# Graph network and expert layers on one core: gate of the group before placed between the halves of a first-layer product, and GpSimd's work, two drains and one transpose reordered

**Profiler page.** The page is one execution under the profiler, slowest core; times in us unless marked ns, Lnnn a source line. Parts: engine busy times, 40 slices in busy tenths (PEclk is TensorE's granted clock), DMA queues, the critical chain, the costliest instruction groups (busy, mean ns, idle before and its releaser), DMA issues. The chain is left out here.

```text
span 429.5 us, 7416 instructions
## 1 busy us (share of the span) xinstructions
PE 395.8 (92%) x2596; PEld 353.0 (82%) x2596; DVE 321.8 (75%) x1096; ACT 216.8 (50%) x424; POOL 211.4 (49%) x199
## 2 busy tenths in 40 slices
PE   6999999999999999999999979899999999999900
PEld 6988888888888887888888858798999898999900
DVE  5488897797788788788887664576987877878750
ACT  3444554544545455444454524365757566575710
POOL 2111434543553553452343140437788488886775
PEclk9899999999999999999999996899999999999975
DMA  7951153323423413312210132104222122320001
GB/s 221 348 196 30 57 180 110 106 87 106 132 66 100 146 52 103 94 44 80 61 51 20 53 105 58 36 3 130 70 77 52 37 72 46 90 65 29 8 14 37
DMA packets 50196, 36.23 MB, mean 84 GB/s; under 512 B 4644, under 2 KB 44554, under 8 KB 50160
## 3 DMA queue, kind: packets, MB, share of 16 engines
q1 hardware_dynamic: 39216, 25.98, 20.5%
q0 software_dynamic: 4608, 6.64, 4.9%
q10 hardware_dynamic: 6336, 3.15, 2.5%
HBM read 19.52 MB, written 19.17 MB: 90 GB/s over the span
## 5 line engine op out<-in xcount | busy, mean ns | idle before, releaser
L420 POOL DMA_INDIRECT out<-y,res_row x80 | 100.2, 1252 | 33.4 <-issue 26.7
L373 POOL DMA_INDIRECT slots<-row,slot_no x64 | 65.4, 1022 | 94.7 <-DVE slot_no L727 50.1
L512 ACT ACTIVATE hid<-bank,b_t 128x512 f32<-128x512 f32 (+1 forms) x100 | 57.5, 606 | 44.2 <-PE bank L895 43.5
L1070 PE MATMUL bank<-w_sb,hid 128*128 128x128 f32 x640 | 75.3, 275 | 0.0
L1070 PEld LDWEIGHTS bank<-w_sb,hid 128*128 128x128 f32 x640 | 73.3, 192 | 0.0
L469 ACT ACTIVATE h_h<-bank 128x512 fp32r<-128x512 f32 x64 | 38.3, 598 | 57.9 <-PE bank L895 57.9
L346 POOL TENSOR_TENSOR rstd<-ve,minus_half 128x4 f32<-128x4 f32 x16 | 16.6, 1036 | 79.7 <-DVE ve L607 79.7
L891 PE MATMUL bank<-ah_h,gw_h 128*128 128x512 f32 x128 | 53.1, 415 | 0.3 <-DVE h_l L638 0.3
L895 PE MATMUL bank<-ah_l,gw_h 128*128 128x512 f32 x128 | 51.6, 403 | 0.0
L892 PE MATMUL bank<-ah_h,gw_l 128*128 128x512 f32 x128 | 50.2, 392 | 0.0
L638 DVE SCALAR_TENSOR_TENSOR h_l<-bank,h_h 128x512 fp32r<-128x512 f32 x64 | 43.5, 683 | 1.8 <-ACT h_h L469 1.4
(11 more groups left out here) (121 smaller groups left out, 862.4 us busy)
## 6 DMA issues: line engine op xcount, KB each, us to landing
slots<-no_row SPq DMA_DIRECT2D x4, 1320.0 KB, 8.1
row<-in_x SPq DMA_DIRECT2D x16, 256.0 KB, 3.1
out<-row SPq DMA_DIRECT2D x16, 256.0 KB, 3.4
taken<-slots SPq DMA_DIRECT2D x15, 264.0 KB, 3.0
xin<-in_x ACTq DMA_DIRECT2D x12, 256.0 KB, 2.8
w_in<-in_L_ffn_w SPq DMA_DIRECT2D x8, 256.0 KB, 4.1
w_sb<-in_L_ffn_w SPq DMA_DIRECT2D x8, 256.0 KB, 4.5
taken<-slots SPq DMA_DIRECT2D x10, 132.0 KB, 3.1
```

What stands on the lines that cost most here:

```text
L373: nc.gpsimd.indirect_dma_start(out=slots, out_offset=bass.IndirectOffsetOnAxis(slot_no[g % 2][:, j:j + 1], 0), in_=row[g % 2][:, j, :], in ...
L420: nc.gpsimd.indirect_dma_start(out=out_rows, out_offset=bass.IndirectOffsetOnAxis(res_row[n % YR][:, t:t + 1], 0), in_=y[n % YR][:, t, :], ...
L512: nc.scalar.activation(hid[:, k, cols], ps_h[k][:, cols], ACT.Relu, bias=b1_t[:, e * FC + k:e * FC + k + 1]).then_inc(hid_set, 1)
L1070: op = mm(ps_y[n % 2][:, t * P:(t + 1) * P], hid[:, k, t * P:(t + 1) * P], w2_sb[:, e, k, :], start=k == 0 and t == 0, stop=k == FC - 1 an ...
```

**Old kernel.**

| what | value |
|---|---|
| measured, median of 3 | 428.79 us (428.56 to 429.76) |
| the profiled execution | 431.26 us, span 429.5 us |
| busy share of PE, DVE, ACT, GpSimd | 92%, 75%, 50%, 49% |
| 181 to 241 us (four steps of the first stage): PE busy | 60.0 of 60.0 us |
| 240 to 260, 260 to 280, 280 to 300 us: PE busy of 20 us | 16.64, 18.26, 19.01 us |
| the same stretches, granted clock of TensorE | 0.99, 0.76, 1.00 |
| GpSimd's last indirect DMA is issued at | 424.73 us |

**Computes.**

```python
h = relu(einsum('nm,bmh->bnh', adj * adj, layernorm(x) @ W1))      # 128 -> 256
h = relu(einsum('nm,bmh->bnh', adj * adj, h @ W2))                 # 256 -> 512
x = x + einsum('nm,bmh->bnh', adj * adj, h @ W3)                   # 512 -> 128
# experts: T = 8192 tokens of 128, E = 8, C = 1280 places each
t = layernorm(x).reshape(T, 128)
probs = softmax(t @ gate_w + gate_b); idx = argmax(probs); prb = max(probs)
pos = number of earlier tokens with the same idx; kept = pos < C
buf[idx, pos] = t
y = relu(buf @ w1 + b1) @ w2 + b2                                   # 128 -> 512 -> 128
x = x + nan_to_num(y[idx, min(pos, C - 1)] * (prb * kept))
```

**Patch.** On TensorE, in the steps before the last, the four transposes of the gate (gate_t) move from behind layer B of the next group to between its two halves, the gate's logits from behind the first half of layer E to straight behind layer B, and the counts from behind layer C's first chunk to the middle of layer E. In the last step gate_t moves from before layer E to behind its first two chunks. ScalarE's copies follow the order of gate_t. On GpSimd w1_low moves from behind the scatter to behind power2, one step later; the scatter of group 14 moves behind power2 of group 15, and the two drains after result blocks 6 and 13 become one after block 10. SyncE issues the first block's load (load_taken(0)) ahead of the last row load. The transpose of the biases b1 moves from behind layer A of group 0 to behind layer A of group 1.

```diff
@@ sync, group(g) @@
                         sp.wait_ge(scattered[(g + 1) % 2], 16 * GB * uses(g - 1))
+                    if g == NG - BACK:
+                        sp.wait_ge(scattered[(g - 2) % 2], 16 * GB * uses(g - 2))
+                        load_taken(0)
                     load_row(g + 1)
-                if g == NG - BACK:
-                    sp.wait_ge(scattered[(g - 2) % 2], 16 * GB * uses(g - 2))
-                    for n in range(HEADS):
-                        load_taken(n)
+                    if g == NG - BACK:
+                        for n in range(1, HEADS):
+                            load_taken(n)
@@ gpsimd, step(i) @@
                 if i > 0:
                     power2(i - 1)
+                if 3 <= i < 3 + E:
+                    w1_low(i - 3)
                 if i + 3 < NG:
                     power1(i + 3)
                 if i in (8, 12):
                     nc.gpsimd.drain()
-                if i > 0:
-                    if i - 1 == NG - BACK:
-                        heads_loaded()
+                if 0 < i < NG - 1:
                     scatter(i - 1)
-                if 2 <= i < 2 + E:
-                    w1_low(i - 2)
...
             power2(NG - 1)
+            heads_loaded()
+            scatter(NG - 2)
             scatter(NG - 1)
...
             for n in range(NB):
                 results(n)
-                if n in (6, 13):
+                if n == 10:
                     nc.gpsimd.drain()
@@ scalar, step(i) @@
                 if not last:
-                    layer_b(i + 1)
+                    layer_b(i + 1, range(1))
                 if not first:
                     gate_t(i - 1)
+                if not last:
+                    layer_b(i + 1, range(1, 2))
@@ tensor @@
             layer_a(0)
-            pe.wait_ge(small_in, 48)
-            nc.tensor.transpose(ps_s[:, 0:E * FC], b1_in[:, :], ident[0:E * FC, 0:E * FC]).then_inc(b1_done, 1)
             keep_clock(ps_e, 4)
...
             layer_a(1)
+            pe.wait_ge(small_in, 48)
+            nc.tensor.transpose(ps_s[:, 0:E * FC], b1_in[:, :], ident[0:E * FC, 0:E * FC]).then_inc(b1_done, 1)
@@ tensor, step(i), behind layer_d(i, 3) @@
-                if not last:
-                    layer_b(i + 1)
-                if not first:
-                    gate_t(i - 1, last)
-                layer_e(i, range(J2 // 2))
-                if last:
+                if last:
+                    layer_e(i, range(2))
+                    gate_t(i - 1, last)
+                    layer_e(i, range(2, 3))
                     pe.wait_ge(xn2_t_set, i)
                     transposes(0)
-                if not first:
                     gate_logits(i - 1)
-                layer_e(i, range(J2 // 2, J2))
-                if not last:
-                    layer_c(i + 1, range(J1 - 1))
-                if last:
+                    layer_e(i, range(3, J2))
                     hidden(0, 0)
                     layer_e_turned(i)
-                if not first:
                     gate_counts(i - 1)
-                if not last:
+                else:
+                    layer_b(i + 1, range(GB // 2))
+                    if not first:
+                        gate_t(i - 1)
+                    layer_b(i + 1, range(GB // 2, GB))
+                    if not first:
+                        gate_logits(i - 1)
+                    layer_e(i, range(J2 // 2))
+                    if not first:
+                        gate_counts(i - 1)
+                    layer_e(i, range(J2 // 2, J2))
+                    layer_c(i + 1, range(J1 - 1))
                     layer_e_turned(i)
                     layer_c(i + 1, range(J1 - 1, J1))
```

More of the change, by code:

```diff
@@ L453, in layer_a, with layer_b @@
                 high(ax_h[:, :], ps_a[:, :], ax_h_set)
-            def layer_b(g):
-                for k in range(2):
+            def layer_b(g, halves=range(2)):
+                for k in halves:
                     act.wait_ge(b_done, 2 * g + k + 1)
@@ L920, in layer_a, with layer_b @@
                 op.then_inc(a_done, 1)
[L922 to L926, removed]
+            def layer_b(g, graphs=range(GB)):
+                if 0 in graphs:
+                    pe.wait_ge(ax_h_set, g + 1)
+                    pe.wait_ge(ax_l_set, g + 1)
+                for j in graphs:
                     dst = ps_b[j // 2][:, (j % 2) * H1:(j % 2 + 1) * H1]
```

**Estimate beforehand.** TensorE was taken to bound the first stage and GpSimd's queue of indirect DMAs the end. The terms -2.0 + 2.5 - 6.5 - 1.8 = -7.8 us gave 421 us, range 415.5 to 427.

**Effect.** Faster: a run takes 1.2% less time than it did.

The changed kernel took 423.14 us (median of 4 runs, 422.91 to 423.39), the kernel before 428.68 us beside it (426.68 to 429.76): a ratio of 0.9876, 95% interval 0.9839 to 0.9913. That is 5.5 us or 1.3% faster, clear of the scatter between runs. The traces show more, 429.5 against 421.2 us of span, because the profiled execution of the kernel before (431.26 us) was itself 2.6 us above the median of its timed runs, and that of the changed kernel (422.91 us) was not. Four of the 44 later runs of the kernel before (430.5 to 432.3 us at a mean clock of 0.964 to 0.968) counted as slow and are left out of the ratios, and the traced execution, at 431.26 us and 0.965, is like them, so the two traces differ by more than usual runs of the two kernels do.

The account below looks back on a forecast made before the run.

Parts of the forecast that it names:

- Start: Before the first steps: without TensorE's 1.85 us wait for the biases' DMA, layer B of group 0 starts earlier, -2.0 us.
- Steps: Graph-layer steps: moving w1_low gains 4.5 us, the early gate loses 7 us, together +2.5 us.
- first term: Gate order in the steps: TensorE wants logits' input and chosen experts too soon, 0.5 us on each of 14 steps, +7 us.
- second term: Eight weight steps: w1_low no longer delays power2, short xn2 waits go, about 0.5 us each, -4.5 us with step 8's drain.
- Hand-over: Last step and hand-over: first-block wait shrinks about 2 us, 1.7 us xn2 wait vanishes, part of slow clock spared, -6.5 us.
- Tail: Kernel's end: one GpSimd drain of about 3 us with its restart goes, about 1.8 us reaching the end, -1.8 us.

**Why the prediction was right in its total and wrong in its parts.**

The forecast was 421 us, 7.8 us less than before; measured were 423.14 us, 5.5 us less. The main cause of the gain is the hand-over from the graph layers to the experts, where TensorE no longer waits 3.1 us for the first loaded rows and 1.7 us for the last group's normalised rows and no longer runs at the lower clock behind those waits: that stretch fell from 37.1 to 26.3 us in the traces. The earlier start gave about 3 us more. Half of what start, hand-over and tail gained in the traces is paid back in the 15 steps between, which grew by 8.6 us. With the gate alone put back to its old place the kernel took 414.05 us.

That the total came so near is luck. Against the traces, which show 8.3 us, the forecast was 6.1 us too good in the steps, and too cautious by 0.9 us at the start, 4.2 us in the hand-over and 1.9 us in the tail; the errors cancel to 0.5 us (with 0.4 us lost in a stretch that the forecast left out). The direction was forecast rightly, with a chance of 0.89; forecast (1.8% less) and outcome (1.3% less) are both small changes.

**Start: forecast -2.0 us, measured -2.9 in the trace; 3.1 us with the transpose alone put back.** The mechanism was right: TensorE waited for the biases' DMA before work that needs no biases. The size was too small because I took the wait for the start of layer B and not the clock: behind the wait the first products run at 1.2 GHz (0.21 us from one to the next), without it at 2.4 (0.12). Layer B started 2.5 us earlier and layer D 2.9.

**Steps: forecast +2.5 us, measured +8.6.** This sum had two terms: 7 us lost by the early gate, and 4.5 us gained by moving GpSimd's weight subtraction out of the way of its powers for VectorE's second normalisation. How long a step with weight work lasts, in us, in the four kernels that combine the two:

| | subtraction at its old place | at its new place |
|---|---|---|
| gate at its old place | 15.63 | 15.34 |
| gate early | 16.23 | 16.40 |

The first term was right. The early gate was put at 0.5 us a step, by the late copy for the logits and the late choice of experts; in the steps without weight work it is 15.64 - 15.07 = 0.57 us, of which the gaps ahead of logits and counts are 0.44, and in the weight steps with the subtraction at its old place 0.60. The second term failed. By itself the move gains 0.29 us in each of eight steps, 2.3 us in all instead of 4.5, and beside the early gate it gains nothing and costs 0.17 us a step. I counted where GpSimd's own time goes but not what runs on VectorE at the same moment. At its new place the subtraction (1.28 us) lies beside VectorE's second normalisation, whose four operations then take 1.88 us instead of 1.11. The 0.77 us go through the chain normalisation, first normalisation of a later group, statistics, choice of experts, which VectorE runs without a gap: from the start of the second normalisation to the choice of experts it is 6.51 us in a weight step and 5.75 in a step without weight work. The early gate has just taken the slack out of that chain: TensorE waits 0.85 us for the choice in each of eight steps, and a weight step takes 16.40 us where it took 15.63. With the gate at its old place and the subtraction at its new one the clash was there as well (2.09 us), and a weight step took 15.34 us. So it is the two together that cost. Putting the subtraction back to its old place, with the gate early, did not free the steps (16.23 us): it then lies beside a copy of four elements per partition, which takes 0.98 us instead of 0.16, on the same chain.

The Trainium skill, page "GPSIMD Engine Reference", section "8. Key points", says that GpSimd shares its SBUF interfaces with VectorE, with contention where VectorE's instruction is in a 2-port mode or has two SBUF inputs. The traces agree as far as they go: beside the subtraction VectorE's operations from SBUF to SBUF took 0.77 to 0.98 us longer, and the copy ended when the subtraction did. In which mode they ran, no trace shows.

**Hand-over: forecast -6.5 us, in the traces -10.7.** The waits were read rightly and each was worth what stood in the profile or more. With the scatter of group 14 put back ahead of GpSimd's powers for the last group the kernel took 427.26 us, 4.1 more; with TensorE's order in the last step and the later load of the first block put back together 425.43 us, 2.3 more; and the early gate gave this stretch 1.3 us. The forecast took 2 us off the first wait and 1.7 off the second, which leaves 2.8 us for the clock. In the traces both waits went whole (4.8 us), and so did the low clock, 0.76 over 20 us, which is 4.8 us as well. So the clock behind the waits is what I sized too small; in the kernel with scatter 14 put back a wait of 2.25 us was followed by 8 us at a clock of 0.5 to 0.6, which cost 3.4 us more.

This is also why the measured gain is smaller than the traced one and depends on the run. Of 25 runs of the kernel before beside four of the experiments, the quickest took 422.88 us at a mean clock of 0.981, the slowest 428.52 us at 0.968: 0.013 of 425 us is 5.5 us, all of the difference. The traced execution had 0.965. The changed kernel had 0.983 to 0.985 in all four runs and stayed within 0.5 us. So in its quickest run the kernel before was as quick as the changed one (422.91 us), and the runs suggest that what the change buys in the median is mostly a clock that no longer falls. No trace of such a quick run is kept, so whether it had the waits without the low clock stays open. The Trainium skill, page "TensorE: Matmul & The Clock Gate", section "What's actually happening", states that the same kernel shows differing numbers of matmuls at the lower clock, at its start, from run to run. These runs agree in so far as the mean clock of one kernel differs between them; that trace has the low clock in the middle of the span, behind waits, as well as at the start.

The parts do not add up one by one. Put back singly, the gate changed the time by -9.1 us, the weight subtraction by -0.9, the scatter of group 14 by +4.1, the drains by -0.4, the last step with the load by +2.3 and the bias transpose by +3.1, together -0.9 us, while the kernel before is 5.5 us slower than the changed one. Of the difference of 6.4 us, 3.7 are the table above: (15.63 + 16.40 - 15.34 - 16.23) x 8. The rest, 2.7 us, is no more than the kernel before differs between its three sets of runs (medians of 425.87, 427.9 and 428.68 us) and is open.

**Tail: forecast -1.8 us for the drain, not confirmed.** The tail is 3.7 us shorter in the traces (4.7 to GpSimd's last issue, 1.0 given back in landing), but with both drains put back the kernel took 422.78 us, no more than the changed one, and GpSimd's last issue moved by only 1.3 us against TensorE; with the subtraction put back and the drain left single it moved by the same 1.3. The forecast took a removed gap of 3 us as time off the end. The gaps were 5.09 and 3.26 us in the kernel before, and the one that is left is 6.09 us, so 2.3 us went and not 3. And GpSimd makes up for a gap in part: four issues of 0.97 us with 0.30 between them need 5.1 us of each block's 6.8. It does so only in some blocks. In others one issue takes 2.35 us and one 1.3, four issues fill the 6.8 us, and its distance to VectorE stays. Why the kernel before ended some 3.4 us later still is open: there GpSimd stayed 6.4 us behind VectorE from block 8 to block 13, while with both drains in the changed kernel it came from 5.0 to 3.7 us within one block and stayed there, with the same slow issues. That it depends on which VectorE operations an issue falls beside would fit, but no run isolates it.

**What to carry to other kernels.**

When an engine is full, a small product that is moved earlier must have its input that much earlier too: follow the whole chain of operations to it, on every engine, and count per step; here 0.57 to 1.06 us in each of 14 steps gave back half of what was gained elsewhere. Before moving work on GpSimd, look at what VectorE does in the same microsecond and whether that lies on the chain; here work off the path slowed work on it. Two parts of a change that are each small can cost more together than singly, so try them in all four combinations. A wait of TensorE can cost more than itself when the products behind it run at the lower clock, as they did here behind waits of 1.7 to 3.1 us (4.8 us lost beside 4.8 us waited); behind the waits of 0.85 and 1.3 us of the changed kernel the clock stayed at 1.00. And a kernel whose time spreads over 5 us from run to run is to be compared at the same mean clock before a difference is given to a cause.

**What the runs showed of the hardware that I had not expected.**

A VectorE copy of 128x4 elements took 0.98 us instead of 0.16 beside a GpSimd subtraction of 128x512, and ended when that ended. Two gaps of 5.15 and 3.27 us for two drains on GpSimd, in place of one of 6.09 us, left the kernel's time as it was (422.78 against 423.14 us). And the time of the kernel before spread by 5.6 us over 25 runs; between the quickest and the slowest the mean clock (0.981 and 0.968) accounts for all of it.
